# New order, bank, eviction and zero-matmul tables for a four-layer transformer kernel

## What was changed

All tables that hold the order are replaced: the turns of the four engines, the banks, the engine of some evictions, the zero matmuls and the table loads. The pieces themselves and what they compute stay as they were. The sum of the digits of `FILL_DIGITS` goes from 286 to 455 (units of 128 columns), and the pieces that have one from 53 to 103. Of the window stage's bank evictions for `q` and `k`, VectorE makes 7 instead of 2; of the copies of transposed probabilities, 30 instead of 32.

```diff
-EX_ON_V = [[0, 0, 0, 0], [2, 11, 10, 14], [10, 14, 10, 10], [0, 8, 0, 0], [7100], [7], [1]]
-WINDOW_ON_V = {'q': [0, 0, 0, 0], 'k': [1, 0, 0, 1]}
+EX_ON_V = [[0, 0, 0, 0], [15, 15, 15, 7], [15, 0, 0, 0], [0, 0, 0, 0], [20937], [3], [3]]
+WINDOW_ON_V = {'q': [1, 0, 1, 1], 'k': [1, 1, 1, 1]}
...
 TAKEN = [
-    ("qeerrrggggrqggeerrreeggqeerrqrrgeggrrrqmmeeeqeeeqoofqmmeemmmqooeoggmmmggfmmmmfmmggmmmfmmmhhmfgmo"
+    ("rggeerrreeggrrqeeeeqrrgggghqrrqeeeeerrrrqeeeegqqqmmqmmggemmmggmmmggmmmggmmmmffmmmmmffffgmmooffao"
...
-    "000000000000000000000000000000000000000100000000000000000000000000000000000000000000000000000000",
-    "000000000000010001000000001000000000000000000001000000000000000000000000000000000000000000000000",
-    "00010130004060000000000000000000000000000000000000000000000000000000000010006040000a000100200000",
-    "00000000100030000010000010000000100570000i600000000000000000000012000000201000040000000020100070",
-    "0100000a0000000000000000000000000000000086l65000f020086l60000m66000f020085",
+    "000000100000000000000000000000000000100000000000000000000000000000000000000000000000000000002000",
+    "200000000000000000000000000000002120001001000000000000000000000000000000000000000000000000000000",
+    "00000000324230010000210000000000100000000000000000000000000000000020350000043070410000d00000200a",
+    "00400240003002000000060027020040220262281002511010f020600ib2a47004252011120010100200010600220002",
+    "0000302200092b0000000000000000000000000000000048o280040320369z90000b860209020400",
 ]
-LOAD_LATER = [0, 7, 123, 32, 32, 95, 140, 114, 144, 29]
+LOAD_LATER = [1, 0, 0, 3, 1, 3, 1, 1, 0, 0, 4, 0]
```

More of the change, by code:

```diff
@@ L394 @@
 TAKEN = [
-    ("qeerrrggggrqggeerrreeggqeerrqrrgeggrrrqmmeeeqeeeqoofqmmeemmmqooeoggmmmggfmmmmfmmggmmmfmmmhhmfgmo"
[L396 to L399, removed]
-     "mmmaaaaaiiiimmmmmmmmaaaaaaaaaaaiiiimmmmmmmmaaa"),
@@ L401 @@
[L401 to L408, removed]
@@ L409 @@
-    ("qqqqqqaaccabaacqcbdaadccbdabddicdbaiccbiikdkkbdkabalcldjlbjljjcacdbdbdbaaaaa"),
+    ("rggeerrreeggrrqeeeeqrrgggghqrrqeeeeerrrrqeeeegqqqmmqmmggemmmggmmmggmmmggmmmmffmmmmmffffgmmooffao"
+     "ooaooaofooffoooffoaffoofaoohhoofooiihiihoommcnnmnnmcfnnnhhhnnnnnncnhnnhhnnnhhnchhnncmmhhppppnnkk"
+     "kkbaphoopppaboobapppppooppppppacpppcbcappbcacdjjjjacadandciiiinnndammmmdnnllllmmccapkkappapkkppb"
+     "aoadidobdcioooiiodbcdcbdcbmmdbdddcllclklbkpbpppbkkppbmmdjjdjdommjndadlllnnnannoabooboobcalacpbcb"
+     "jjjacjpppccannppdcdndnnnacbdccbcabaaaddbabbaabdccbabbbdadddbbddiiiiiimmmmiiimmimmmiiiiimmmmmimmm"
+     "mmmaaaaaiiiimmmmmmmmaaaaaaaaaaaiiiimmmmmmmmaaa"),
@@ new lines @@
+    ("geegeeggqeeeeqeggggghqqqeeqeeqeeeeqqeqgggggggggfffffffaffaafffffffhhfiiiihhmmcfmmhhhhcchhhhhhhhh"
+     "kkkbkaooooaabbcccaadjjjccjaandidiiinnnmmmmallllccakkppaakpkbdidcdibcbiddcciddbblldillkkbkdbjjjdd"
+     "kjakllabalbcblclcjjajcjjdcacdadcabcccbbacaaaaabdbbadbdcdbbbbddddbadiiiiimiimiiimmiiiiiimmmaaaaaa"
+     "iiiimmaaaaaaaaaaiiiimmaa"),
+    ("rrrrrrrrrrerrrrgqmmmemmmmmmmmmmmmmgmooooaooofoooaoaoooooiioiinnncfnnnnnnnhnnnnccnnmpppnpkkhkkbap"
+     "pppppoppppapcpbacbpcajjdjjciiiiddlnmlllakkppaakdokbioooodidcbbmmdicicllbllkppppbkpmmkdjjjmnddojk"
+     "nnnalnlooooblaacbbljpcpjpcpjpjdnnnnncadbbdbbdaacdbiiiimmiiiiiimmiiiimmmmiimmmaiiiimmmmaaaaaiiiim"
+     "mmma"),
@@ L410 @@
+    ("qqqqqqqaaaccbdaabcccacbcddaaddibbidcdabbiikkdkklaclabblccldjjjjcadbdbbdaaaaa"),
 ]
 BANK_DIGITS = [
[L412 to L415, removed]
@@ L416 @@
-    "54125421541203542103542054123054130245132013240513240513240513240513240513240513",
+    "012345012345013540213524103524103524102435012041230545123405123403152430154230514230145203214502",
+    "345102354013254102351340251432051345123405123510425314025134052130425123045213045025401231052430",
+    "521430521340251342053131421304251304132053420351452104305240153103123542350123124312431243145324",
+    "021531420342013513540501341314502502532150321540315031254240210423523150342105342105432103251045",
@@ L417 @@
+    "21541541341230125430125012435012540312540254310254310254310254310254310254310254",
 ]
 FILL_DIGITS = [
-    "000000000000000000000000000000000000000100000000000000000000000000000000000000000000000000000000",
-    "000000000000010001000000001000000000000000000001000000000000000000000000000000000000000000000000",
-    "00010130004060000000000000000000000000000000000000000000000000000000000010006040000a000100200000",
-    "00000000100030000010000010000000100570000i600000000000000000000012000000201000040000000020100070",
```

## What the kernel has to compute

```python
x = x + gate_a * (softmax(q k^T * scale) v @ W_proj + b)          # layer 0: full self-attention
x = x + cross_attention(_ln(x), context); x = x + gate_m * mlp(x) # layer 0: cross, then gelu MLP
x = x + g_msa * window_attention(x)                               # layer 1: windows of 64, shifted by 32
x = x + g_mca * topk_cross_attn(x)                                # layer 1: jax.lax.top_k(scores, 16) of 77 keys
x = x + g_mlp * swiglu(x)
x = x + g_msa * masked_self_attention(rope(x))                    # layer 2
x = x + g_x * cross_attention(x); x = x + g_mlp * mlp(x)
return x + (cross_attention(ada_ln(x)) @ Wp + bp)                 # layer 3
```

## The kernel as it stood

| what | value |
|---|---|
| time, median of 3 runs | 282.97 us (281.95 to 283.37) |
| span of the profiled execution, slowest core | 281.6 us |
| spans of the 8 cores | 276.0 to 281.6 us |
| TensorE busy | 253.3 us (90%) |
| VectorE busy | 215.2 us (76%) |
| ScalarE busy | 190.4 us (68%) |
| GpSimd busy | 90.3 us (32%) |
| chain that ended last | TensorE 55%, VectorE 25%, ScalarE 9% |

### One profiled run, no edit

The page is one execution under the profiler, slowest core; times in us unless marked ns, Lnnn a source line. Parts: engine busy times, 40 slices in busy tenths (PEclk is TensorE's granted clock), DMA queues, the critical chain, the costliest instruction groups (busy, mean ns, idle before and its releaser), DMA issues.

```text
span 281.6 us, 8366 instructions; the slowest of 8 cores (276.0 to 281.6 us)
## 1 busy us (share of the span) xinstructions
PE 253.3 (90%) x3036; PEld 176.8 (63%) x3049; DVE 215.2 (76%) x871; ACT 190.4 (68%) x533; POOL 90.3 (32%) x144
## 2 busy tenths in 40 slices
PE   5969999999989999999989999677999999878875
PEld 2535666556657778877767786356789757634532
DVE  5379999999863457589999968999999999345361
ACT  4525477789999979889699745568562587505542
POOL 4300046120308472033883516837651000000110
PEclk9779999999999999999999759968999999999999
DMA  6889500000000000000000000000000000000000
GB/s 141 244 260 335 218 2 4 3 2 4 2 3 9 0 2 2 3 2 3 0 0 5 5 0 3 0 2 2 0 3 0 2 0 2 3 0 3 1 0 12
DMA packets 3073, 9.07 MB, mean 32 GB/s; under 512 B 779, under 2 KB 2008, under 8 KB 2648
## 3 DMA queue, kind: packets, MB, share of 16 engines
q1 hardware_dynamic: 2528, 8.34, 9.8%
q10 hardware_dynamic: 504, 0.18, 0.2%
HBM read 8.41 MB, written 0.07 MB: 30 GB/s over the span
## 4 chain that ended last, share of the span: by engine, by line
PE 55%; DVE 25%; ACT 9%; issue 5%; DMA 3%; POOL 2%; SPq 0%; DVEq 0%; ACTq 0%; POOLq 0%
PE bank L1405 15%; PE outputs L1717 6%; PE bank L1458 4%; DVE left L1345 4%; PE bank L1527 3%; PE bank L1658 3%; DVE top L1339 2%; DVE left L1132 2%; DVE top L1351 2%; ACT PQ L1048 2%; PE outputs L1733 2%; DMA ada_then_heads<-in_ada 2%; PE bank L1601 2%; PE bank L1621 2%; PE bank L1568 2%
## 5 line engine op out<-in xcount | busy, mean ns | idle before, releaser
L842 POOL TENSOR_TENSOR rstd<-veps,half_neg 128x1 f32<-128x1 f32 x27 | 15.2, 561 | 117.4 <-DVE veps L1118 117.4
L1315 DVE TENSOR_REDUCE mmax<-bank 128x1 f32<-128x512 f32 x64 | 40.4, 683 | 4.2 <-PE bank L1527 3.9
L943 ACT ACTIVATE PT<-bank 128x512 f32<-128x512 f32 x64 | 35.0, 602 | 5.0 <-PE bank L1658 4.3
L1048 ACT ACTIVATE PQ_others<-bank,shift 128x77 f32<-128x77 f32 (+1 forms) x144 | 33.2, 344 | 7.4 <-DVE shift L1348 5.8
L1048 ACT ACTIVATE PQ<-bank,shift 128x77 f32<-128x77 f32 (+2 forms) x80 | 25.5, 437 | 13.3 <-DVE shift L1324 11.0
L1324 DVE TENSOR_REDUCE shift<-bank 128x4 f32<-128x308 f32 (+2 forms) x56 | 26.7, 516 | 7.3 <-PE bank L1568 4.0
L945 ACT ACTIVATE PT<-bank 77x512 f32<-77x512 f32 (+2 forms) x40 | 22.5, 603 | 4.7 <-PE bank L1405 3.9
L1206 DVE COPY PT<-bank 77x512 f32<-77x512 f32 (+2 forms) x32 | 21.2, 681 | 5.3 <-PE bank L1405 5.3
L1405 PE MATMUL bank<-ident,PQ_others 128*77 128x128 f32 (+1 forms) x144 | 22.8, 297 | 1.6 <-ACT PQ_others L1048 1.4
L1421 PE MATMUL bank<-spread_out 128*128 128x512 bf16 (+3 forms) x89 | 22.1, 319 | 0.8 <-issue 0.3
L858 POOL TENSOR_SCALAR left<-left 128x308 f32<-128x308 f32 x16 | 15.7, 982 | 19.7 <-DVE left L1132 18.7
(11 more groups left out here) (169 smaller groups left out, 581.0 us busy)
## 6 DMA issues: line engine op xcount, KB each, us to landing
W<-in_w SPq DMA_DIRECT2D x1, 1920.0 KB, 25.9
ada_then_heads<-in_ada SPq DMA_DIRECT2D x1, 1664.0 KB, 10.4
Wg<-in_raw SPq DMA_DIRECT2D x1, 1088.0 KB, 20.1
rows<-in_row SPq DMA_DIRECT2D x1, 896.0 KB, 17.2
context_then_hidden<-in_wc SPq DMA_DIRECT2D x1, 512.0 KB, 14.2
rope<-in_rope SPq DMA_DIRECT2D x1, 512.0 KB, 20.3
vrows<-in_vrow SPq DMA_DIRECT2D x1, 448.0 KB, 12.9
W<-in_w SPq DMA_DIRECT2D x1, 384.0 KB, 20.4
```

What stands on the lines that cost most here:

```text
L943: act.activation(to, frm, ACT.Exp, scale=SCALE).then_inc(ready_by_scalar.sem, 1)
L1048: ins = act.activation(unturned(b, n)[:, k], src[:, k], ACT.Exp, bias=shift[:, b, n % slots, i:i + 1], scale=1.0 if s == TOPK16 else -1.0)
L1315: dve.tensor_reduce(mmax[:, b, t, h:h + 1], src[:, :], AX, ALU.max).then_inc(empty, 1)
```

## On the chip

The edit cost 2.2% of the run time.

| | median | lowest to highest | ratio to before, 95% interval |
|---|---|---|---|
| before | 282.97 us | 279.62 to 283.54 (5 runs) | |
| changed | 289.22 us | 287.46 to 303.62 (5 runs) | 1.0217 (1.0115 to 1.0319) |
| changed, timed a second time | 287.52 us | 286.32 to 290.71 (4 runs) | 1.0213 (1.0132 to 1.0293) |

The kernel became about 2.1% slower, 6 to 7 us (the 95% interval of the first timing reaches from 1.2 to 3.2%). In two of the five first runs the cores of one die had a granted clock near 0.87 and the time was 303 us; the ratio leaves them out.

The account below looks back on a forecast made before the run. The slowest core sets the time, its extra length over the fastest coming from TensorE's granted clock. The sum was 282.97 - 5.6 (clock held) - 1.5 (better mix) + 3 (zero matmuls), about 279 us; predicted 279.0 us, range 273.5 to 284.0 us.

Parts of the forecast that it names:

- The last stages are a chain of dependent steps that no order shortens.: End of the kernel: a chain of dependent steps that no order shortens; no term in the sum was given for it.
- Holding the clock before 167 us is worth up to 5.6 us: Core 4 at 1.2 GHz from 161 to 167 us, core 0 at 2.4 GHz: avoiding that fall gains up to 5.6 us.
- paid in full: Core 4's fall from 161 to 167 us costs its full time, since TensorE binds there, busy all 6.00 us.
- The second fall, near 185 us, is cheap: Core 4, about 185 us: VectorE, busy 5.93 of 6.00 us, sets the pace whatever the clock.
- A better mix of the top-16 work with array work: 1 to 2 us.: VectorE's top-16 work, better mixed with array work, gains 1 to 2 us more; 1.5 in the sum.
- 169 more units of zero matmuls at 0.11 us each, 18.6 us.: Zero matmuls before the banks, most mid-order, add 18.6 us of TensorE; half estimated to land in waits or replace 1.2 GHz time.
- 3 us for added zero matmuls where TensorE binds.: Zero matmuls that fall where TensorE binds: a loss of 3 us set against the gains.
- The strongest way to the slower side: Zero matmuls paid where TensorE is busy, some core still falls, 5.6 us gain lost: about 286 us; slower by over 0.5%: 0.19.
- Five more window evictions on VectorE against two copies fewer: even.: VectorE's load: five window evictions move to it, two copies of probabilities leave it; taken as even.

## Review

### Why the prediction was wrong

The forecast was 279.0 us, 1.4% faster; the kernel took 289.22 us, 2.2% slower (287.52 us, 2.1%, when timed again). **The main cause, of about half of the loss: the new zero-matmul table lets TensorE's clock fall to 1.2 GHz twice in the tail, the chain of dependent steps from the last value sum of the masked self-attention to the end, and that costs 5.1 us on about every second core.** With only the last 35 digits of that table put back, the changed kernel took 284.24 us, 1.0102 of the kernel before, and the tail took 36.7 to 37.5 us on all cores in place of 42 us on every second one. The fall that the new tables did take away, near 185 us, had cost nearly nothing, since VectorE sets the pace there. The other half of the loss, 1%, is a body (from the first row-maximum matmul to the tail) that is some 2 us longer. It is lost between the first and the last score matmul of the window attention (the window stretch), which takes 55 us before and 59 us in the changed kernel on cores with TensorE at 1.2 GHz for the same 6.8 us in it; which of the new tables does that is not shown.

- *"The last stages are a chain of dependent steps that no order shortens."* True, and it ended the inquiry too early: no table shortens the chain, but one can lengthen it. I had counted zero matmuls in total (286 to 455 units) and not where they went. In the tail they fell from 168 to 159 units, and moved: 6 to 2 before the first query projection, 22 to 11 before the last layer's first transpose, 15 to 0 and 15 to 9 before the transposes of probabilities. This was the missing term, put at nothing: 5.1 us on half of the cores.
- *Holding the clock before 167 us is worth up to 5.6 us, by the spans of core 4 (281.6 us) and core 0 (276.0 us).* This step failed twice. Its size was wrong: core 4 had its first row-maximum matmul at 20.4 us and core 0 at 17.3 us, so 3.1 us of the 5.6 were lost in the opening; the bodies differ by 224.4 - 221.9 = 2.5 us. Over the trace of before, the five cores with such a fall have bodies of 223.7 us in the mean and the three without 221.6 us: 2.1 us. Nor was the fall paid in full, as the prediction had it: 6.8 us at 1.2 GHz in the window stretch made it 54.9 to 55.1 us long in place of 52.9 to 53.2, so 1.9 us and not half of 6.8. And the change didn't hold the clock: all 8 cores now fall between 144 and 166 us, with TensorE busy 6.00 of 6.00 us in most windows of 6 us there.
- *The second fall, near 185 us, is cheap, as VectorE sets the pace there.* This was right. Without zero matmuls in the body a core of the old order was at 1.2 GHz for 20.5 us behind the window stretch in place of 6.8 us, and took 71.0 us there in place of 69.9.
- *A better mix of the top-16 work with array work: 1 to 2 us.* From the last window scores to the masked self-attention's first value sum the time fell from 69.9 to 68.0 us on most cores, and how much of that is the missing fall isn't told apart. But from the first row-maximum matmul to the last window scores the time grew, from 139.7 to 142.0 us before to 143.4 to 145.7 us, and the masked self-attention's value sums took 12.7 us in place of 11.7, so the sum is a loss.
- *169 more units of zero matmuls at 0.11 us each, 18.6 us.* This was a misreading. The zero matmul that adds 0.11 us to the chain of waits at 255.29 us has 256 columns, which is two units (`255.13 0.27 PE L1421 MATMUL bank<-spread_out 128*128 128x256 bf16 x1`). At 0.054 us a unit the 169 are 9 us, an estimate from the 0.43 us that two matmuls of 512 columns took in the chain.
- *3 us for added zero matmuls where TensorE binds.* In the window stretch they cost 1.7 us at falls of the same length (59.0 us with them and 57.3 without, at 6.8 us at 1.2 GHz), but without them the clock fell for longer, and on balance they changed nothing that can be measured: without any of them in the body the changed order (with the old tail) took 1.0132 of before, with them 1.0102. The strongest way to the slower side, zero matmuls paid for while some core still falls, was right in that all cores still fell. But its 286 us came near the time by luck: over half of 18.6 us on top of 282.97 us is 292 us and more, and the tail, the larger loss, wasn't in it.
- *Five more window evictions on VectorE against two copies fewer: even.* VectorE's busy time in the body went from 188.1 to 189.0 us before to 191.5 to 192.2 us. In the old order the same five evictions, moved alone, gave 286.07 us, 1.0218 of before, with TensorE standing for one of them for 2.6 us. So it isn't even there, but the run mixes their load with where their turns were put.

**What stays open.** Why the new order is slower in the window stretch. The zero matmuls aren't the whole of it, since without them in either kernel the body is still 2.9 us longer (225.55 against 222.65). The clock isn't either: the cores of the changed kernel were at 1.2 GHz between 140 and 168 us for 41 us in all, as before, and the stretch is 4 us longer on cores with the same 6.8 us. VectorE has 3 us more to do there, and that may be it; but both experiments that moved five evictions (back to ScalarE in the changed order, 295.9 us; to VectorE in the old one, 286.07 us) made stalls of their own. The new turns of the engines, the banks and the table loads were not tested apart. Nor was it tested which single digit of the tail lets the clock fall.

### What to carry to other kernels

Price a fall of TensorE's clock by what binds in that stretch. Here 13.7 us more at 1.2 GHz cost 1.1 us where VectorE was busy 99% of the time (in the old order without zero matmuls), and 13.7 us in a chain of dependent steps cost 5.1 us. The mean clock doesn't tell: over the eight cores it was 0.969 before and 0.973 in the changed kernel, which was slower. Where the slowest of 8 cores counts, look at every core of the trace and cut it at instructions that both kernels have: a difference of two spans mixes the opening, the body and the tail, and an event that hits each core every second time is in nearly every run. Compare stretches at falls of the same length, as their number changes from trace to trace with the same instructions. Before pricing an instruction by a row of a chain, look up its size: a row of 0.11 us was two units here, not one. And a turn moved between engines has to be placed with care in the queue that takes it, or the move measures its own stall.

### What the runs showed of the hardware

With the same instructions the clock falls to 1.2 GHz on some cores of a chip and not on others: in the changed kernel the stretch from the masked self-attention's last value sum to the end had two falls on 4 and then 5 of 8 cores and none on the others but at the very end, and its length is one of nearly two values, 36.9 to 37.1 or 41.9 to 42.0 us. The Trainium skill ("TensorE: Matmul & The Clock Gate", section "What's actually happening") says that the window over which the chip watches the array runs freely and doesn't start with the kernel, so that the point at which the clock changes depends on where in it the first matmul lands. The trace agrees in so far as one program met both outcomes, 36.9 and 42.0 us.

The mean granted clock of a core says little by itself: the old order without zero matmuls in the body had a core at 0.957 with a span of 276.4 us, the changed kernel one at 0.957 with 285.7 us.

And 296 units (of 128 columns) of zero matmuls, whose records cover up to 29.9 us of TensorE's busy time before the tail, could be taken out with no gain that the runs resolve (1.0132 with an interval of 1.0048 to 1.0216 against 1.0102 with 1.0059 to 1.0145): that TensorE is busy 92% of the span doesn't say that all of its work sets the pace.
